# One user list for each PSUM bank, single-step column chains, and a new order of all engines in a two-layer quantised FFN

**Profile.** One profiled execution on the slowest core, in us unless ns is written; L12 is line 12 of the kernel. 1 busy time (PEld: TensorE's weight loads), 2 busy tenths in 40 slices (PEclk: granted clock), 3 DMA queues, 4 the chain that ended last, 5 costly groups with the idle time before them and its releaser, 6 DMA issues.

```text
span 1137.4 us, 19657 instructions
## 1 busy us (share of the span) xinstructions
PE 975.4 (86%) x5838; PEld 601.5 (53%) x5838; DVE 970.1 (85%) x985; ACT 937.7 (82%) x1140; POOL 436.7 (38%) x812
## 2 busy tenths in 40 slices
PE   0555568999999999999999999999999999998873
PEld 0443235555555555655555555565555565555541
DVE  2775349989999999999999999999999999998664
ACT  6786778888889888999888888888888899888531
POOL 0002333444544444444454444445454444442100
PEclk9987689999999999999999999999999999999986
DMA  9580000000000000000000000000000000000000
GB/s 361 203 320 14 12 12 12 13 22 22 21 21 20 18 5 20 21 21 21 21 21 21 21 21 21 21 21 21 21 21 20 20 20 19 14 10 11 10 13 16
DMA packets 27876, 43.80 MB, mean 39 GB/s; under 512 B 11716, under 2 KB 11972, under 8 KB 26436
## 3 DMA queue, kind: packets, MB, share of 16 engines
q1 hardware_dynamic: 27844, 43.40, 11.0%
HBM read 35.00 MB, written 8.39 MB: 38 GB/s over the span
## 4 chain that ended last, share of the span: by engine, by line
ACT 25%; issue 23%; PE 21%; POOL 17%; DVE 9%; DMA 2%; POOLq 1%; ACTq 1%; SPq 1%; DVEq 0%
PE pG L1056 6%; ACT scratch L595 5%; PE pU L1099 5%; ACT arena L582 4%; ACT L582 3%; PE pO L1111 3%; POOL col L400 3%; POOL col L469 3%; ACT arena L607 3%; PE pU L1056 2%; ACT arena L627 2%; PE pT L1044 2%; POOL col L398 2%; POOL xb L412 2%; ACT scratch L561 2%
## 5 line engine op out<-in xcount | busy, mean ns | idle before, releaser
L1044 PE MATMUL pT<-ident,arena 128*128 128x128 f32 x1024 | 149.2, 273 | 9.6 <-DVE arena L872 5.3
L1044 PEld LDWEIGHTS pT<-ident,arena 128*128 128x128 f32 x1024 | 123.7, 141 | 60.2 <-issue 18.4
L1056 PE MATMUL pG<-w_t,xq_t 128*128 128x512 bf16 x512 | 132.6, 394 | 24.4 <-DVE arena L820 21.1
L1099 PE MATMUL pU<-had,arena 128*128 128x128 f32 x1024 | 140.8, 281 | 14.0 <-ACT arena L634 13.2
L1099 PEld LDWEIGHTS pU<-had,arena 128*128 128x128 f32 x1024 | 126.6, 191 | 30.0 <-ACT arena L634 25.4
L1111 PE MATMUL pO<-w_t,arena 128*128 128x512 bf16 x512 | 126.3, 380 | 11.0 <-ACT arena L607 10.9
L1056 PE MATMUL pU<-gate_up_t,xq_t 128*128 128x512 bf16 x512 | 131.8, 380 | 0.0
L1056 PE MATMUL pG<-gate_up_t,xq_t 128*128 128x512 bf16 x512 | 127.9, 383 | 2.8 <-DVE xq_t L864 2.8
L804 DVE TENSOR_TENSOR arena<-arena 128x1024 f32<-128x1024 f32 x96 | 117.3, 1222 | 2.7
L1111 PE MATMUL pO<-down_t,arena 128*128 128x512 bf16 x512 | 117.0, 382 | 0.3 <-ACT arena L654 0.3
L805 DVE TENSOR_TENSOR arena<-arena 128x1024 f32<-128x1024 f32 x96 | 117.0, 1218 | 0.0
(11 more groups left out here) (108 smaller groups left out, 2118.0 us busy)
## 6 DMA issues: line engine op xcount, KB each, us to landing
x<-in_x_dram SPq DMA_DIRECT2D x32, 256.0 KB, 2.8
out_dram<-y SPq DMA_DIRECT2D x32, 256.0 KB, 2.8
gate_up_t<-in_L_ffn_w_dram SPq DMA_DIRECT2D x4, 1024.0 KB, 8.9
arena<-in_L_ffn_w_dram SPq DMA_DIRECT2D x4, 1024.0 KB, 13.4
arena<-in_L_ffn_w_gate_dram SPq DMA_DIRECT2D x4, 1024.0 KB, 19.6
arena<-in_L_ffn_w_up_dram SPq DMA_DIRECT2D x4, 1024.0 KB, 6.0
arena<-in_L_ffn_w_down_dram SPq DMA_DIRECT2D x4, 1024.0 KB, 10.6
cw<-in_L_cond_weights_dram SPq DMA_DIRECT2D x128, 16.0 KB, 1.9
```

Source lines behind the costliest of these rows:

```text
L1044: last = nc.tensor.transpose(dst[:, b * P:(b + 1) * P], src[:, (first + b) * P:(first + b + 1) * P], ident[:, :])
L1056: last = nc.tensor.matmul(dst[:, :], x_t[:, k, :], w_t[:, k, n * D:(n + 1) * D], start=(k == 0), stop=(k == KD - 1))
L1099: last = nc.tensor.matmul(pU[bank(UP_HADS, "had", n)][:, b * P:(b + 1) * P], inter_t[:, 4 * n + b, :], had[:, :], start=(b == 0), stop=(b ...
```

**Timings so far.**

- median of 3 runs: 1138.19 us
- profiled execution, its own time: 1139.31 us
- its span: 1137.4 us
- TensorE busy: 975.4 us, 86%
- VectorE busy: 970.1 us, 85%
- ScalarE busy: 937.7 us, 82%
- GpSimd busy: 436.7 us, 38%

**Task.**

```python
def rms_norm(x): return x * rsqrt(mean(x * x, -1) + EPS)
def act_quant(x, top):                       # top: 127 in layer 0, 128 in layer 1
    s = top / clip(max(abs(x), -1), 1e-5)
    return clip(round(x * s), -128, 127) / s
def weight_quant(w):
    s = 1 / clip(mean(abs(w)), EPS)
    return clip(round(w * s), -1, 1) / s

# layer 0: w1 (2048 x 512), w2 (512 x 2048)
c0 = einsum('bct,bcd->bdt', x, cond0[subject]) + bias[subject][:, :, None]
h = gelu(silu(act_quant(rms_norm(c0)) @ weight_quant(w1).T + b1))
h = layer_norm(h, g, b)
x = x + act_quant(rms_norm(h)) @ weight_quant(w2).T + b2
# layer 1: gate and up (2048 x 512), down (512 x 2048)
c1 = einsum('bct,bcd->bdt', x, cond1[condition])
i = silu(act_quant(c1) @ weight_quant(gate).T) * (act_quant(c1) @ weight_quant(up).T)
x = x + act_quant(fwht(i)) @ weight_quant(down).T    # Walsh-Hadamard over 2048
```

**Change tried.** Each of the eight banks gets a list of users of any kind, and a stage may write its bank when the one user ahead of it in that list has been read. Each GpSimd chain is cut into single steps `k`, which can stand anywhere in the order; the bodies of the steps are as before, but for the waits of the factor columns (`d0`, `d2`, `dg`, `cu`, `dd`), which name an earlier step of the chain. The order of the calls in every engine's `step` is another. The last weight is loaded ahead of the first tile and prepared in one piece after it, where its rounding, clipping and turning came after the second. Below, the orders of GpSimd are shown as a diff, those of ScalarE, VectorE and TensorE as they are after the change; the other chains are cut like `chain_x0`.

```diff
-        pG = [psum(f"pG{n}") for n in range(2)]
-        pU = [psum(f"pU{n}") for n in range(2)]
-        pT = [psum(f"pT{n}") for n in range(2)]
-        pO = [psum(f"pO{n}") for n in range(2)]
-        UPS = (
-            ("up1", 1, 2), ("up1", 2, 2), ("up1", 3, 2), ("gate", 0, 4), ("gate", 1, 4), ("gate", 2, 4),
-            ("up1", 0, 1), ("gate", 3, 4))
-        UP_HADS = (
-            ("had", 2, 5), ("had", 3, 5), ("up2", 0, 4), ("up2", 1, 4), ("up2", 2, 4), ("had", 0, 4),
-            ("had", 1, 4), ("up2", 3, 4))
-        TURNS = (
-            ("inter", 2, 5), ("inter", 3, 5), ("h", 0, 3), ("h", 1, 3), ("h", 2, 3), ("x1", 0, 4),
-            ("x0", 0, 1), ("h", 3, 3), ("inter", 0, 4), ("inter", 1, 4), ("y", 0, 5), ("y", 1, 5))
-        PRODUCTS = (
-            ("x1", 0, 4), ("x0", 0, 0), ("second", 0, 3), ("down", 0, 5))
-        SQUARES = (
-            ("h", 0, 3), ("x0", 0, 1), ("v", 0, 3))
-        def bank(users, what, part):
-            return [user[:2] for user in users].index((what, part)) % 2
-        def user_before(users, what, part, u, tile, turns):
+        banks = [psum(f"pB{n}") for n in range(8)]
+        BANKS = (
+            (("gate", 1, 4), ("up2", 2, 4), ("up1", 2, 1)),
+            (("up2", 0, 4), ("inter", 0, 4), ("had", 0, 4), ("had", 1, 4), ("up1", 3, 1)),
+            (("had", 3, 4), ("second", 0, 2)),
+            (("x0_t", 0, 1), ("up1", 0, 1), ("inter", 1, 4), ("inter", 2, 4), ("had", 2, 4), ("h", 1, 2), ("h", 3, 2)),
+            (("gate", 0, 4), ("gate", 3, 4), ("y", 0, 5), ("down", 0, 5)),
+            (("up2", 1, 4), ("up2", 3, 4), ("inter", 3, 4), ("x1", 0, 3), ("x1_t", 0, 3)),
+            (("gate", 2, 4), ("up1", 1, 1), ("h", 0, 2)),
+            (("x0", 0, 0), ("y", 1, 5), ("h", 2, 2)))
+        SQUARES = (("h", 0, 2), ("x0", 0, 0), ("v", 0, 2))
+        def bank(what, part=0):
+            return next(psum_bank for psum_bank, users in zip(banks, BANKS) if (what, part) in [user[:2] for user in users])
+        def user_before(users, what, part, u, tile):
             at = [user[:2] for user in users].index((what, part))
-            for back in range(turns, 2 * len(users) + 1, turns):
+            for back in range(1, 8 * len(users) + 1):
                 before, part_before, lag = users[(at - back) % len(users)]
...
+            load_raw(DOWN)
...
-            def chain_x0(u, tile):
+            def chain_x0(u, tile, k):
                 par = tile % 2
-                pool.wait_ge(ssq0_ready, done(u, tile, 1))
-                hold()
-                nc.gpsimd.tensor_scalar(c("ms0", par), c("ssq0", par), 1.0 / D, EPS, ALU.mult, ALU.add)\
-                    .then_inc(chain0, 1)
-                pool.wait_ge(chain0, done(u, tile, 6, 1))
-                nc.gpsimd.tensor_tensor(c("r0", par), c("ms0", par), rsqrt, ALU.pow).then_inc(chain0, 1)
-                pool.wait_ge(chain0, done(u, tile, 6, 2))
-                pool.wait_ge(amax0_ready, done(u, tile, 1))
-                quantise(chain0, u, tile, 6, 2, c("mx0", par), c("inv0", par), c("q0", par), c("d0", par),
-                         c("amax0", par), c("r0", par), 127.0, wcol[:, W1, 3:4])
+                if k == 0:
+                    pool.wait_ge(ssq0_ready, done(u, tile, 1))
+                    hold()
+                    nc.gpsimd.tensor_scalar(c("ms0", par), c("ssq0", par), 1.0 / D, EPS, ALU.mult, ALU.add)\
+                        .then_inc(chain0, 1)
+                elif k == 1:
+                    pool.wait_ge(chain0, done(u, tile, 6, 1))
+                    nc.gpsimd.tensor_tensor(c("r0", par), c("ms0", par), rsqrt, ALU.pow).then_inc(chain0, 1)
+                elif k == 2:
+                    pool.wait_ge(amax0_ready, done(u, tile, 1))
+                    pool.wait_ge(chain0, done(u, tile, 6, 2))
+                    hold()
+                    nc.gpsimd.tensor_scalar(c("mx0", par), c("amax0", par), c("r0", par), EPS, ALU.mult, ALU.max)\
+                        .then_inc(chain0, 1)
+                elif k == 3:
+                    pool.wait_ge(chain0, done(u, tile, 6, 3))
+                    nc.gpsimd.tensor_tensor(c("inv0", par), c("mx0", par), recip, ALU.pow).then_inc(chain0, 1)
+                elif k == 4:
+                    pool.wait_ge(chain0, done(u, tile, 6, 4))
+                    hold()
+                    nc.gpsimd.tensor_scalar(c("q0", par), c("inv0", par), c("r0", par), 127.0, ALU.mult, ALU.mult)\
+                        .then_inc(chain0, 1)
+                else:
+                    pool.wait_ge(chain0, done(u, tile, 6, 3))
+                    hold()
+                    nc.gpsimd.tensor_scalar(c("d0", par), c("mx0", par), wcol[:, W1, 3:4], 1.0, ALU.mult, ALU.mult)\
+                        .then_inc(chain0, 1)
...
             def step(u, i):
+                if has(u, i - 2):
+                    mean_h(u, i - 2)
+                if has(u, i - 4):
+                    chain_x1(u, i - 4, 4)
                 if has(u, i - 3):
-                    residual_bias(u, i - 3)
-                if has(u, i - 2):
-                    chain_x0(u, i - 2)
+                    chain_h(u, i - 3, 5)
                 if has(u, i - 5):
-                    chain_x1(u, i - 5)
+                    chain_out(u, i - 5, 0)
+                    chain_out(u, i - 5, 1)
+                    chain_out(u, i - 5, 2)
+                if has(u, i - 2):
+                    rstd_h(u, i - 2, 0)
+                    rstd_h(u, i - 2, 1)
+                if has(u, i - 5):
+                    chain_out(u, i - 5, 3)
+                if has(u, i):
+                    chain_x0(u, i, 0)
+                if has(u, i - 2):
+                    chain_h(u, i - 2, 0)
+                    chain_h(u, i - 2, 1)
+                    chain_h(u, i - 2, 2)
+                    chain_h(u, i - 2, 3)
+                    chain_h(u, i - 2, 4)
+                if has(u, i):
+                    chain_x0(u, i, 1)
+                    chain_x0(u, i, 2)
+                    chain_x0(u, i, 3)
+                    chain_x0(u, i, 4)
+                if has(u, i - 1):
+                    residual_bias(u, i - 1)
                 if has(u, i - 3):
-                    mean_h(u, i - 3)
-                if has(u, i - 6):
-                    chain_out(u, i - 6)
-                if has(u, i - 3):
-                    rstd_h(u, i - 3)
-                    chain_h(u, i - 3)
+                    chain_x1(u, i - 3, 0)
+                    chain_x1(u, i - 3, 1)
+                    chain_x1(u, i - 3, 2)
+                    chain_x1(u, i - 3, 3)
+                if has(u, i):
+                    chain_x0(u, i, 5)
             def prepare(i):
-                if i == 3:
+                if i == 1:
                     pool.wait_ge(w_col, 5)
...
+            act.wait_ge(w_turned, 2 * 4 * CHUNKS)
             def prepare(i):
                 if i == 0:
                     magnitudes(DOWN)
-                    act.wait_ge(w_turned, 2 * 4 * CHUNKS)
+                    round_weight(DOWN)
                 elif i == 1:
-                    round_weight(DOWN)
-                elif i == 2:
                     act.wait_ge(w_clipped, 5 * CHUNKS)
...
             def step(u, i):
                 if has(u, i - 3):
+                    take_h(u, i - 3, 3)
+                if has(u, i - 2):
+                    gelu_h(u, i - 2)
+                if has(u, i - 1):
+                    take_x0(u, i - 1)
+                if has(u, i - 4):
+                    silu_gate(u, i - 4, 0)
+                    silu_gate(u, i - 4, 1)
+                if has(u, i - 2):
+                    square_h(u, i - 2)
+                if has(u, i - 4):
+                    silu_gate(u, i - 4, 2)
                 if has(u, i - 5):
+                    round_y(u, i - 5)
+                if has(u, i - 4):
+                    take_inter(u, i - 4, 0)
+                    silu_gate(u, i - 4, 3)
+                    take_inter(u, i - 4, 1)
+                if has(u, i):
+                    keep_x0(u, i)
+                if has(u, i - 4):
+                    keep_low(u, i - 4, 0)
+                if has(u, i - 5):
+                    take_y(u, i - 5, 0)
+                    take_y(u, i - 5, 1)
+                if has(u, i):
+                    square_x0(u, i)
+                if has(u, i - 2):
+                    square_v(u, i - 2)
+                if has(u, i - 4):
+                    take_inter(u, i - 4, 2)
+                    keep_low(u, i - 4, 1)
+                    take_inter(u, i - 4, 3)
+                if has(u, i - 2):
+                    round_h(u, i - 2)
                 if has(u, i - 3):
+                    keep_x1(u, i - 3)
+                if has(u, i):
+                    round_x0(u, i)
+                if has(u, i - 2):
+                    take_h(u, i - 2, 0)
+                    take_h(u, i - 2, 1)
+                    take_h(u, i - 2, 2)
+                if has(u, i - 3):
+                    round_x1(u, i - 3)
                 if has(u, i - 1):
```

(151 more changed lines are left out.)

319 lines of the change are left out of this document (120 added, 199 removed).

**Effect.** The edit saved 2.3% of the run time.

The kernel takes 1113.68 us after the change, the median of 4 runs (1110.42 to 1113.84), against 1138.91 us before it in the same session (1136.99 to 1141.21, 4 runs). The ratio is 0.9771 (95% interval 0.9745 to 0.9797): faster by 2.3%. The profiled executions have spans of 1137.4 and 1112.0 us, 25.4 us apart.

What follows compares the result with a forecast made beforehand. It took nearly full TensorE and VectorE, plus 1.3 us of latency, to bound the 29.97 us tile. Regaining 0.75 us over some 28 tiles gives 21 us, with ramp and drain moving little: 1117 us, range 1099 to 1139.

Steps and rivals of the forecast that it cites:

- the ramp: Before 240 us, bound by the first tile's chain: moves a few us at most, the last weight's one-piece preparation a possible cost.
- The floor: Steady tile: TensorE and VectorE nearly full, so no order of the same instructions gets under about 28.7 us a tile.
- Half to two thirds of the latency comes back: Steady tile: of 1.3 us latency above the floor, 0.75 us a tile returns, 21 us over some 28 tiles.
- three waits: Latency in 24 tiles: ScalarE 31.2 us for h's factor, 26.6 for x1's; TensorE 19.4 for a copy out of its bank.
- The q1 step clear of the butterfly: GpSimd's x1 chain: earlier x1 amax puts its three steps beside PSUM reads; one step took 1.28 us beside the butterfly.
- The drain: The 77.4 us at the end, bound by the last tile's chain: should move by a few us at most.
- The rival: Seven users of one bank make TensorE wait, 0.4 us more a tile over 28 tiles: 1149 us; chance of slower 0.13.

**Why the prediction was right, and which of its steps were wrong.**

The prediction was 1117 us, between 1099 and 1139, and the kernel takes 1113.68 us, 0.9771 of the time before. Direction and total hold, but two steps of the sum missed, and they largely cancel: the tile gave 33.7 us where 21 were forecast, and the ramp took 14.1 us where a few at most were. That the total came within 4 us is in part luck.

The main cause of the gain is a shorter tile in the steady part: 28.79 us where it was 29.92 us, and over the 31 intervals from the first to the last GELU 884.5 against 918.2 us, 33.7 us less. TensorE's idle time inside the tile is what went. In 720 steady us it is busy 699.4 us for 25.0 tiles, where it was busy 687.1 us for 24.1; some 75 matmul records are missing after the change, and with an estimated 16 us for them its work is 28.6 us a tile both times and its idle time 0.2 instead of 1.4 us. The largest wait that went is the one for the rounded x1 that TensorE turns, 12.0 us in 24 tiles. The change as a whole gives this gain; of its parts two were shown to be needed. With the new order kept and the banks put into four pairs by kind (a new set of pairs, not the old one) the tile takes 31.61 us and the kernel 1195.8 us, 4.8% over the kernel before: products then wait until their bank has been read, 1.1 us of the 2.8 us a tile at the Hadamard product alone. With the lists kept and two VectorE operations swapped (the amax of x1 after the second half of the first butterfly stage) TensorE waits 24.5 us in 23 tiles for the rounded x1, the tile takes 29.73 us and the kernel 1143.1 us, 1.0014 of the kernel before (0.9992 to 1.0036), which gives all the gain back. So the gain needs both these bank lists and this order. What the new lists would bring to the old order was not tried, nor what each other move of the order brings.

**The floor: not contradicted, but not shown either.** The prediction said that two engines are nearly full and that no order gets under about 28.7 us a tile. The tile came to 28.79 us, and the chain that ended last is now TensorE's own work, 65% of the span against 21%. That share alone proves little: with the amax swapped it is 65% too, at 29.73 us a tile. A quarter of the first layer's up product left out, 0.86 us a tile, brought 0.29 us (28.50 us a tile, 1103.0 us): TensorE is the limit, and others stand directly behind it. VectorE's busy time fell from 28.1 to 27.5 us a tile with the same instructions, so a busy time read before a change is not a fixed amount.

**Half to two thirds of the latency comes back, 0.75 us a tile: too small.** It was 1.13 us, nearly all that stood between 29.92 us and that floor. Over 31 intervals instead of 28 this is 33.7 us and not 21. Two of the three waits that the prediction named as this latency were read wrongly. ScalarE's wait for the factor that rounds h stayed at 1.2 us a tile (31.2 us in 24 tiles before, 29.4 us after), so it is no part of what came back. And the 19.4 us for a copy are a wait of weight loads; the matmuls of that product waited 8.1 us. That copy, of the turned h, is also the input of the product and not only a matter of its bank.

**The q1 step clear of the butterfly: right in its outcome, wrong in what brings it.** The prediction said that the step that gives q1, the factor that rounds x1, would no longer run beside a long butterfly of VectorE because the amax of x1 moves ahead of the second half of the first butterfly stage. In the kernel before that amax stood ahead of both halves already. It was GpSimd that came late: it was still at the x0 chain and took up the x1 chain 1.34 us behind the amax, and after the change 0.21 us behind it. The residual's bias did not leave the place between the x0 and the x1 chain either: it stood ahead of both, and now stands between them. The q1 step had a median of 1.20 us before and has 0.19 us after, and ScalarE's 26.6 us of waits for it are gone. A GpSimd step of one column was long here when VectorE worked on two SBUF operands (1.20 us at the butterfly, 2.23 us at the centring) and short beside an operation with a PSUM operand: 0.19 us beside the scaling of the first up product. The Trainium skill, "SBUF — State Buffer", section "Who interferes with whom", states that a VectorE instruction with two SBUF inputs contends with a GpSimd instruction that reads SBUF, and that one with at most one does not, outside its two-port modes; these durations agree with both.

That a short q1 step is not enough by itself was shown too. With the residual's bias cut to 32 of its 512 columns in the kernel before, the q1 step took 0.19 us and TensorE's wait for the rounded x1 was gone, and still the tile grew, from 29.92 to 30.55 us (1153.1 us, 1.3% slower): the step that gives yq, the factor that rounds y, slid by half a microsecond into the centring and took 2.23 us instead of 0.27, and TensorE's matmuls waited 45.5 us in 23 tiles for the copy that ScalarE made behind it, where they had waited 4.4 us. What counts is that no column step that someone waits for meets such an operation. After the change stretched steps remain: the power that gives rstd takes 3.35 us at the median, but waits for it come to 1.4 us in all of the run.

**The ramp moves by a few us at most: wrong.** The first GELU comes 14.1 us later. The prediction named the last weight's preparation in one piece as a possible cost, and overlooked what the label does to ScalarE's program: the x0 stages stand a step earlier, so the first tile's product, rounding and GpSimd chain come ahead of three sums over the last weight that had filled idle time. They ended at 98.2 instead of 81.3 us. With these sums alone put back ahead of the first tile the first GELU came at 115.8 us and the kernel took 1102.2 us, 0.9662 of before (0.9634 to 0.9689). In that run a fourth sum, on VectorE, still started 3.5 us later than before, behind the first tile's amax, which fits the 3.3 us that are left. The drain was 5.8 us shorter.

**The rival, a bank with seven users that makes TensorE wait, 0.4 us more a tile: did not happen.** The list is laid out so that each reader is done before the next writer comes. The longest wait of TensorE's matmuls that names a reader is 9.1 us in 24 tiles, at most 0.4 us a tile, against 12.0 and 8.1 us before. Banks can cost more than the rival said, but here it was the four pairs that did, 2.8 us a tile on this order. The Trainium skill, "PSUM — Partial Sum Buffer", section "PSUM bank collisions raise a hardware error", gives the rule to guard PSUM by bank and quadrant of the partitions, or more simply by bank, and not by address. This kernel guards by bank, so every user of a bank is a wait for the next one: with the four pairs a Hadamard product started 0.06 us after VectorE had read what stood in its bank.

**What to carry to other kernels.**

When several in-order engines are each over 90% busy in the steady part, lay out orders and PSUM bank lists together: the order decides which buffer is free when, and a change to either one undid the gain here (31.6 us a tile with four pairs, 29.7 us with one swap, 28.8 us with neither). Judge small GpSimd steps by what VectorE runs beside them and by who waits for them, and check the whole period again after any shift, since shortening one step made this kernel slower. A change of a stage's label also reorders the ramp: look for one-time work that had been filling idle time, here 11 us of 1113.

**What the runs showed of the hardware.**

- A GpSimd step of 0.55 us (its shortest duration in this trace) lasted through two VectorE operations that follow each other. The power step for rstd started at 587.02 us, 0.09 us after the start of the centring, and ended at 590.45 us, when the conversion behind it was over too; its durations in the 24 steady tiles are 3.32 to 3.43 us. The next GpSimd step is recorded from 589.67 us on, so at which point in between the step was held is not shown:

```profile
586.93 2.34 DVE L880 SCALAR_TENSOR_TENSOR arena<-arena,col,g_rows 128x2048 f32<-128x2048 f32 x1
587.02 3.43 POOL L431 TENSOR_TENSOR col<-col,powers 128x1 f32<-128x1 f32 x1
...
589.19 1.22 DVE L958 TENSOR_SCALAR arena<-arena 128x2048 bf16<-128x2048 f32 x1
...
589.67 0.87 POOL L511 TENSOR_SCALAR col<-col,wcol 128x1 f32<-128x1 f32 x1
```

- One GpSimd operation that reads a buffer about to be reloaded cost 7.6 us a tile (37.54 against 29.92 us) when it ran 4.8 us later in the period: TensorE then waited 4.4 us a tile for the load, which had been hidden.
- After such a wait TensorE ran slower. Behind 4.6 us without a matmul the granted clock was 0.50 in the next 4 us (the 1.2 GHz level), and the same two matmuls took 2.07 us where they took 1.02 us in the kernel before; over the steady stretch it was 0.91 against 1.00. So a wait of a few us cost more than its own length.
